# A decoder tower on one core: banks, statistics and orders around the first and last units

**Profiler page.** The page is one execution under the profiler, slowest core; times in us unless marked ns, Lnnn a source line. Parts: engine busy times, 40 slices in busy tenths (PEclk is TensorE's granted clock), DMA queues, the critical chain, the costliest instruction groups (busy, mean ns, idle before and its releaser), DMA issues.

```text
span 2640.2 us, 35093 instructions
## 1 busy us (share of the span) xinstructions
PE 2596.9 (98%) x12970; PEld 2113.9 (80%) x12970; DVE 1191.8 (45%) x3115; ACT 983.5 (37%) x2600; POOL 303.1 (11%) x254
## 2 busy tenths in 40 slices
PE   8999999999999999999999999999999999999997
PEld 6888888888877777888887877788888777778883
DVE  4444444554444344454444443445444344434444
ACT  4544444444243433324334333322423333332232
POOL 4233334332000000100000000010000000000002
PEclk9999999999999999999999999999999999999999
DMA  6466567654544334643343444363444444433432
GB/s 245 159 219 220 200 219 271 217 201 155 176 143 160 134 129 149 214 144 136 131 162 135 152 157 139 136 214 128 144 151 141 143 146 154 152 128 136 144 128 88
DMA packets 135190, 428.82 MB, mean 162 GB/s; under 512 B 15918, under 2 KB 15918, under 8 KB 135022
## 3 DMA queue, kind: packets, MB, share of 16 engines
q1 hardware_dynamic: 127488, 401.15, 43.1%
q0 software_dynamic: 7424, 25.17, 3.4%
q10 hardware_dynamic: 110, 0.26, 0.0%
HBM read 325.86 MB, written 100.66 MB: 162 GB/s over the span
## 4 chain that ended last, share of the span: by engine, by line
PE 95%; ACT 2%; DVE 1%; DMA 1%; issue 0%; POOL 0%; POOLq 0%; SPq 0%; ACTq 0%; DVEq 0%
PE fb L550 22%; PE fb L552 22%; PE fb L551 22%; PE tp L585 5%; PE sc L550 3%; PE sc L551 3%; PE sc L552 3%; PE pv L550 2%; PE sc L637 2%; PE pv L552 2%; PE pv L551 2%; PE fb L646 2%; PE sc L576 1%; PE pv L599 1%; PE fb L631 1%; PE tp L680 1%
## 5 line engine op out<-in xcount | busy, mean ns | idle before, releaser
L550 PE MATMUL fb<-xn_hi,w_both 128*128 128x512 f32 x1504 | 596.4, 397 | 1.1 <-DVE stats L1002 0.8
L552 PE MATMUL fb<-xn_hi,w_both 128*128 128x512 f32 x1504 | 587.5, 391 | 0.0
L551 PE MATMUL fb<-xn_lo,w_both 128*128 128x512 f32 x1504 | 586.2, 390 | 0.0
L550 PE MATMUL fb<-at_hi,w_both 128*128 128x512 f32 x992 | 394.2, 397 | 4.1 <-DVE hacc L997 3.8
L552 PE MATMUL fb<-at_hi,w_both 128*128 128x512 f32 x992 | 387.6, 391 | 0.0
L551 PE MATMUL fb<-at_lo,w_both 128*128 128x512 f32 x992 | 386.8, 390 | 0.0
L814 ACT ACTIVATE prob<-sc,neg_max 128x128 f32<-128x128 f32 (+3 forms) x512 | 263.0, 526 | 291.7 <-DVE neg_max L942 288.5
L550 PEld LDWEIGHTS fb<-xn_hi,w_both 128*128 128x128 f32 x1504 | 282.6, 188 | 77.0 <-issue 18.8
L997 DVE TENSOR_TENSOR hacc<-hacc,fb 128x512 f32<-128x512 f32 x256 | 175.9, 687 | 369.5 <-PE fb L552 369.3
L552 PEld LDWEIGHTS fb<-xn_hi,w_both 128*128 128x128 f32 x1504 | 282.4, 188 | 60.7
L551 PEld LDWEIGHTS fb<-xn_lo,w_both 128*128 128x128 f32 x1504 | 282.8, 188 | 57.1
(11 more groups left out here) (198 smaller groups left out, 3461.4 us busy)
## 6 DMA issues: line engine op xcount, KB each, us to landing
w_both<-qkv_halves SPq DMA_DIRECT2D x280, 512.0 KB, 3.6
w_both<-dense_halves SPq DMA_DIRECT2D x192, 512.0 KB, 4.0
qkv_halves<-w_both SPq DMA_DIRECT2D x96, 512.0 KB, 3.9
dense_halves<-w_both SPq DMA_DIRECT2D x64, 512.0 KB, 3.3
w_raw<-in_w_qkv SPq DMA_DIRECT2D x104, 256.0 KB, 4.4
w_raw<-in_w_dense SPq DMA_DIRECT2D x64, 256.0 KB, 3.5
h_rows<-hacc SPq DMA_DIRECT2D x32, 256.0 KB, 2.2
h_tok<-in_pos SPq DMA_DIRECT2D x12, 512.0 KB, 6.0
```

The source lines that it names most:

```text
L550: pe.matmul(dst, a_hi, b_hi, start=first, stop=False)
L551: pe.matmul(dst, a_hi, b_lo, start=False, stop=False)
L552: return pe.matmul(dst, a_lo, b_hi, start=False, stop=last)
```

**Starting point.**

| what | before |
|---|---|
| the profiled execution, its own time | 2642.0 us |
| its span in the profile | 2640.2 us |
| PE busy | 2596.9 us (98%) |
| DVE, ACT, POOL busy | 1191.8, 983.5, 303.1 us |
| PE busy in 0 to 55 us | 46.07 us |
| PE busy in 55 to 130 us | 70.14 of 75 us |
| PE busy in 590 to 690 us, the last unit of batch 0 | 97.27 of 100 us |
| PE busy in 690 to 770 us, the first unit of batch 1 | 79.10 of 80 us |
| PE busy in 850 to 1200 us | 350.00 of 350 us |
| PE busy in 2560 to 2595 us, the last dense jobs and statistics | 30.03 of 35 us |
| PE busy in 2595 to 2641 us, the last expert layers | 33.49 of 46 us |
| the low half of a weight tile on POOL, x168 | 215.1 us, 1297 ns each |

**Task.**

```python
h = tokens_embedded + 8 * bias + pos_emb          # (4, 512, 1024): gathers from 8 shards, edges corrected
xn = layernorm(h)                                 # over the 1024 features
q, k, v = split(xn @ w_qkv.T)                     # 32 query heads, 8 groups of keys and values, 128 wide
probs = softmax(causal(q @ k.T / sqrt(128)))      # 512 x 512 for each head
h = h + (probs @ v) @ w_dense.T
t = layernorm(h)[:, perm].reshape(-1, 16, 64)
t = gelu(t @ up) @ down                           # 16 separate heads, 64 -> 256 -> 64
h = h + t.reshape(-1, 1024)[:, unperm]
```

**Modification.** The first unit turns V after its first scores and not before them. Of the tokens' transposes X, the first six of a later batch, and of the last batch's Z the first six, go to `pv`. The statistics are taken from two feature blocks of two token blocks at a time, so a Z waits for two dense jobs and not four. A weight tile used ahead of the second unit is stored in the second batch and not in the first (20 tiles are split twice, and not 8). A weight split that would stand right ahead of a Ta comes after it. The last units have another order, and the first of the last normalisations reads the spread statistics from PSUM itself.

```diff
...
-FIRST = ("S0 N0 Q2 H0 Ta0 H1 Tb0 H2 S1 H3 E1 N1 Q3 H4 Ta1 PV0 Tb1 H5 S2 H6 E2 N2 H7 Q0 Ta2 PV1 Tb2 S3 K N3 Q1 Ta3 PV2 "
+FIRST = ("S0 vt E0 N0 Q2 H0 Ta0 H1 S1 Tb0 E1 H2 N1 Q3 H3 Ta1 PV0 Tb1 H4 S2 H5 E2 H6 N2 H7 Q0 Ta2 PV1 Tb2 S3 K N3 Q1 Ta3 PV2 "
          "Tb3 V PV3 VT")
 MID = ("S0 N0 Q2 D0 Ta0 D1 Tb0 S1 N1 Q3 D2 Ta1 D3 Tb1 S2 D4 D5 N2 D6 D7 PV0 Ta2 Q0 Tb2 S3 PV1 K N3 Q1 Ta3 "
        "PV2 Tb3 V PV3 VT")
 STATS = ("S0 N0 Q2 D0 Ta0 D1 Tb0 S1 N1 Q3 D2 Ta1 D3 Tb1 S2 D4 D5 N2 D6 D7 Z0 PV0 Z1 Ta2 Z2 Q0 Tb2 Z3 S3 Z4 PV1 K N3 "
          "Q1 Ta3 Z5 PV2 Z6 Tb3 V Z7 PV3 VT")
-MLP0 = ("S0 N0 Q2 H0 Y0 Y1 H1 Ta0 H2 Tb0 f S1 H3 E1 N1 Q3 H4 Ta1 D0 H5 Tb1 D1 H6 S2 E2 p F D2 H7 D3 N2 D4 D5 D6 D7 u0 "
+MLP0 = ("S0 N0 Q2 H0 Y0 H1 Y1 Ta0 H2 Tb0 f S1 H3 E1 N1 Q3 H4 Ta1 D0 H5 Tb1 D1 H6 S2 E2 p F D2 H7 D3 N2 D4 D5 D6 D7 u0 "
         "u1 PV0 u2 u3 Ta2 Q0 Tb2 S3 P N3 PV1 o K U0 U1 Ta3 PV2 U2 U3 Q1 Tb3 V PV3 VT")
...
          "PV1 K N3 Q1 Ta3 PV2 Tb3 V PV3 VT")
-TURN = ("S0 N0 Q2 D0 Ta0 La4 D1 Tb0 S1 N1 Lb4 Q3 Ta1 X0 D2 Tb1 X1 S2 D3 D4 N2 X2 D5 X3 D6 X4 D7 X5 PV0 X6 Ta2 X7 Tb2 S3 "
-        "PV1 Q0 N3 K Q1 Ta3 PV2 Tb3 V PV3 VT")
-LAST = ("S0 N0 Q2 D0 Ta0 D1 Tb0 S1 N1 Q3 W D2 Ta1 PV0 Tb1 S2 D3 D4 N2 D5 Ta2 PV1 Tb2 S3 D6 N3 D7 PV2 Ta3 d0 Tb3 d1 "
-        "PV3")
+TURN = ("S0 N0 Q2 D0 Ta0 La4 D1 Tb0 S1 N1 Lb4 Q3 Ta1 X0 D2 Tb1 X1 S2 D3 X2 D4 N2 X3 D5 X4 D6 X5 D7 X6 PV0 Ta2 X7 S3 Tb2 "
+        "E3 PV1 Q0 N3 K Q1 Ta3 PV2 Tb3 V PV3 VT")
+LAST = ("S0 N0 Q2 D0 Ta0 D1 Tb0 S1 N1 Q3 W D2 Ta1 PV0 Tb1 S2 D3 N2 D4 Ta2 PV1 Tb2 S3 D5 N3 D6 PV2 Ta3 D7 Tb3 d0 PV3 "
+        "d1")
 START = ("A G0 G1 G2 G3 w0 w1 w2 J0 J1 B0 B1 La0 B2 Lb0 B3 La1 J2 X0 X1 w3 Lb1 C0 B4 B5 La2 J3 X2 X3 Lb2 C1 w4 B6 B7 La3 "
-         "X4 X5 Lb3 a0 C2 a1 X6 X7 C3 a2 a3 Q0 K Q1 V VT")
-REST = "D0 D1 D2 D3 D4 Z0 Z1 D5 Z2 Z3 D6 D7 Z4 Z5 Z6 Z7 Y0 Y1"
+         "X4 X5 Lb3 a0 C2 a1 X6 X7 C3 a2 a3 Q0 K Q1 V")
+REST = "D0 D1 D2 Z0 D3 Z1 D4 Z2 D5 Z3 D6 Z4 D7 Z5 Z6 Z7 Y0 Y1"
 def unit(order, b, g):
...
                 out.append(Step("E", b, g, i))
+        elif kind == "vt":
+            out.append(Step("VT", b, g, 0))
         elif kind in ("Q", "K", "V", "VT"):
...
 def aside(s):
-    return s.b > 0 and s.kind == "H"
+    return s.b > 0 and (s.kind == "H" or s.kind == "X" and s.i < 6 or s.kind == "Z" and s.b == B - 1 and s.i < 6)
...
             place = max(place, self.at[user[m - RW]])
+            if STEPS[place + 1].kind == "Ta":
+                place += 1
             self.splits[STEPS[place]].append(m)
-        late = [self.tiles[self.tile[s] + half] for s in ALONE for half in range(2)]
+        late = [t for t, u in zip(self.tiles, user) if self.at[u] < self.at[Step("S", 0, 1, 0)]]
         self.raws = [m for m, u in enumerate(user) if u.b == 0 or u.b == 1 and self.tiles[m] in late]
...
         shift = sb("shift", [P, TT], F32)
-        stats2 = sb("stats2", [P, TT, 2, 6], F32)
+        stats2 = sb("stats2", [P, TT, 4, 6], F32)
         moments2 = sb("moments2", [P, TT, 2], F32)
...
                 elif s.kind == "Z":
-                    half, c = s.i // 4, s.i % 4
+                    f, c = 2 * (s.i // 2), 2 * (s.i % 2)
                     if c == 0:
-                        pe.wait_ge(*free(Step("D", s.b, G - 1, 4 * half + 3)))
-                    four(s, lambda j: hacc[:, 4 * half + j, c * P:(c + 1) * P])
+                        pe.wait_ge(*free(Step("D", s.b, G - 1, f + 1)))
+                    four(s, lambda j: hacc[:, f + j % 2, (c + j // 2) * P:(c + j // 2 + 1) * P])
                 elif s.kind == "Y":
...
                     act.wait_ge(job_full, full(s))
+                    if s.b == B - 1:
+                        act.wait_ge(end_scaled if s.i else end_centred, 1)
                     act.activation((rstd2 if s.i else mean2)[:, :], fb[:, bank(s), :], copy)\
...
                 elif s.kind == "Z":
-                    half, c = s.i // 4, s.i % 4
-                    dve.wait_ge(job_full, full(s))
-                    dve.bn_stats(stats2[:, c, half, :], fb[:, bank(s), :]).then_inc(bank_free[bank(s)], 1)
+                    dve.wait_ge(*filled(s))
+                    for j in range(2):
+                        ins = dve.bn_stats(stats2[:, 2 * (s.i % 2) + j, s.i // 2, :],
+                                           product_at(s)[:, 2 * P * j:2 * P * (j + 1)])
+                    ins.then_inc(free(s)[0], 1)
                     if s.i == 7:
+                        dve.wait_ge(*free(Step("Z", s.b, 0, 5)))
                         dve.wait_ge(*free(Step("Z", s.b, 0, 6)))
...
                 elif s.kind == "end P":
+                    at = end_y[:, s.i, :]
+                    means, rstds = mean2[:, :], rstd2[:, :]
+                    dve.wait_ge(end_turned[s.i], 16)
                     if s.i == 0:
+                        means, rstds = (fb[:, bank(Step("Y", s.b, 0, n)), :] for n in range(2))
+                        dve.wait_ge(job_full, full(Step("Y", s.b, 0, 0)))
+                    elif s.i == 1:
                         dve.wait_ge(*free(Step("Y", s.b, 0, 0)))
-                    at = end_y[:, s.i, :]
-                    dve.wait_ge(end_turned[s.i], 16)
-                    dve.tensor_tensor(at, end_rows[:, s.i, :], mean2[:, :], ALU.subtract).then_inc(end_centred, 1)
+                    dve.tensor_tensor(at, end_rows[:, s.i, :], means, ALU.subtract).then_inc(end_centred, 1)
                     if s.i == 0:
+                        dve.wait_ge(job_full, full(Step("Y", s.b, 0, 1)))
+                    elif s.i == 1:
                         dve.wait_ge(*free(Step("Y", s.b, 0, 1)))
                     dve.wait_ge(end_centred, s.i + 1)
-                    dve.tensor_tensor(at, at, rstd2[:, :], ALU.mult).then_inc(end_scaled, 1)
+                    dve.tensor_tensor(at, at, rstds, ALU.mult).then_inc(end_scaled, 1)
                 elif s.kind == "end O":
...
```

**After the run.** The edit saved 0.92% of the run time.

The kernel after takes 2616.57 us (median of four, 2615.59 to 2617.17), beside 2640.95 us for the kernel before on the same chip. The ratio is 0.9908 with a 95% interval of 0.9895 to 0.9920: about 24 us, or 0.9%, faster. The profiled execution took 2617.17 us.

A forecast was written before the change was run, and what follows sets the result against it. The prediction took TensorE, busy in 98% of the span, to bound the kernel. Start 4.5, last units 3.9 and end 4.0, less 1.4 at the seam, gave 11.0 us, so 2629.3 us, between 2622.0 and 2636.0.

The forecast's parts named there:

- the last units of batches 0 to 2: Last units of batches 0, 1 and 2: 1.0 us from waits for `fb`, 0.3 us from turns, 3.9 us in all.
- the cost at the seam of batches 0 and 1: Seam of batches 0 and 1: twelve more tiles split there, put at a loss of 1.4 us.
- the end: End of the kernel: shorter waits for eviction, dense jobs and spread statistics, and a shorter chain, to give 4.0 us.
- the start: Start: 3.0 us of the wait for V and 1.5 us ahead of the turned probabilities, 4.5 us in all.
- TensorE bounds the kernel: Whole kernel: TensorE busy in 98% of the span, so only its idle time at start, batches' last units and end can be won.
- the short transposes in the values' bank: Last units of batches 0 to 2: six of eight transposes in `pv` leave dense jobs `fb` nearly alone, 1.3 us each.
- the first scores fill the wait for V: Start: scores placed first cover TensorE's 3.2 us wait for the copy of V, 3.0 us taken.
- Splits behind Ta: Start: with twelve tiles' stores gone and splits moved behind Ta, 1.5 us of 2.5 us ahead of the turned probabilities.
- the 15.6 us: Seam of batches 0 and 1, strongest slower case: twelve splits delay weights or copies by 15.6 us, about 2643.5 us; slower 0.03.

**Why the prediction was wrong.**

The kernel was forecast at 2629.3 us, in 2622.0 to 2636.0, and took 2616.57 us: the side was right and the gain more than twice the 11.0 us forecast. Of the 13.8 us by which the shortening of the profiled span (24.8 us) exceeds the forecast, the last units of batches 0 to 2 make 7.17 us, a stage that the forecast left out (units 1 to 6) 3.35 us, the cost at the seam of batches 0 and 1 that didn't come 1.40 us, the end 1.17 us, the start 0.16 us and the rest 0.55 us. A unit here is the work of one batch and one key group; unit 0 is the first, unit 31 the last.

- **TensorE bounds the kernel; only its idle time can be won, and that stands at the start, in the last unit of a batch and at the end.** The first part is right: in units 10 to 14, where TensorE never waited, both traces have the same lengths within 0.02 us. The rest failed twice. Of the 24.8 us, 8.1 us came out of recorded busy time. And units 1 to 6, the middle of batch 0, gave 3.35 us: they had a wait of 0.3 us each before, and only units like 10 to 14 were without one.
- **The last units of batches 0 to 2 give 1.3 us each, 3.9 us.** This is the term that failed most. They gave 3.53, 3.77 and 3.77 us, 11.07 us, the largest part of the outcome. Two errors met. I took 1.0 us of the 1.2 us of waits for the two alternating PSUM banks (`fb`) and 0.3 us of the 1.0 us of waits for the turned probabilities, but both went entirely, with a small third one; in unit 15 that is 2.46 us of recorded idle time, 1.16 us more than forecast. And I priced a wait by its recorded idle time, which left out another 1.31 us there. A dense job's stall behind the transposes shows 0.43 us idle, but from start to start it cost 1.04 - 0.36 = 0.68 us, since the tails of the matmuls before it count as busy.
- **The cause there: the short transposes in the values' bank (`pv`).** Right in kind, but only half of it. With the transposes put back in the alternating banks, the four waits for `hacc` (the addition that empties a bank) returned and these three units took 8.13 us more. With the old order put back and the transposes left in `pv`, no dense job waited, but the units took 8.50 us more, because the product with the values waited 1.5 us for the bank that it now shares, and the next turn 0.9 us; in the new order the scores of the fourth head stand ahead of that turn. In unit 15 the new order alone saves 0.81 us, the new bank alone 1.04 us, both 3.77 us.
- **The start gives 4.5 us, 3.0 of them because the first scores fill the wait for V.** The sum is near (start and unit 0 gave 4.66 us), but by luck, as the way to it was wrong. With V turned ahead of the scores again the kernel took 2616.33 us, the same, and start and unit 0 some 1.1 us more at the same granted clock. With the twelve stores put back into the first unit (and their tiles' second split taken out of the second batch), start and unit 0 took 119.03 us, as in the kernel before: the raw weight loads then took 4.5 us to land and not 2.8 us (medians), ScalarE waits for them, and V and the exponentials wait behind ScalarE. And the new order of unit 0 brought a wait that the sum had no term for: TensorE stands idle 2.1 us until ScalarE, behind the second head's exponentials, has copied a bank out.
- **Splits behind Ta (the first half of a turn of probabilities): counted inside the first 130 us only, at part of 1.5 us.** Too small. With the splits ahead of Ta again the kernel took 2622.15 us; units 1 to 6 alone lost 3.41 us (448.70 against 445.29 us), since a stall of 0.3 us idle stood in each of them, unit 7 lost 0.59 us and unit 0 1.2 us. The waits for turned probabilities in those units were in the trace, too short each to look like anything.
- **The end gives 4.0 us.** The last unit and what follows gave 5.17 us, and the waits moved as forecast: the one for the last head's eviction fell from 2.0 us to nothing, those of the transposes for `hacc` from 1.5 to 0.3 us, the one for the normalised rows from 1.5 to 0.9 us. The wait for the statistics stayed, 2.9 and 3.1 us. Of the 5.17 us, 1.31 us are again recorded busy time. How the gain divides among the steps was not run.
- **Twelve more splits at the seam of batches 0 and 1 cost 1.4 us.** They cost nothing to be seen: the first batch's last unit took 78.36 us with them and 78.35 us without, and the units from 8 to 14 took 566.20 us, before 566.37 us. So the 15.6 us by which these splits could have held up the weights didn't come either.

The main cause of the measured outcome is that last unit of a batch: 11.07 of 24.8 us, won by the bank and the order together, but for 0.59 us that the splits behind Ta gave in the first of the three. The end (5.17 us), start and unit 0 (4.66 us, most of it by the stores) and units 1 to 6 (3.35 us, by the splits behind Ta) make up most of the rest.

**What to carry to other kernels.**

With two PSUM banks in turn, a short job between two long ones leaves the first long one's eviction no time; give the short jobs another bank, and then move them away from the work that owns that bank, since one without the other won little here. Price a stall of TensorE from start to start against the same place without a stall, and multiply by how often the unit comes: 0.3 us idle in a unit was worth 0.55 us. An early wait of an engine whose work stands in one order, such as ScalarE's for a raw weight load, is paid by everything behind it, so ask what traffic the load competes with, and what stands ahead of it in its queue, before you reorder its customers.

**What the hardware showed that was not expected.**

TensorE's clock did not fall alike in kernels with the same wait. In the kernel after, in the one with V turned early and in the one with the transposes back in the alternating banks, TensorE waits 2.1 us for line 859 in unit 0, but only in the first is the granted clock down behind it. The windows behind that wait, first in the kernel after:

```profile
82.00:85.00 3.00, 3.00 (x9) 2.31 (x8) 0.00 (x0) 0.00 (x0) 0.00 (x0) 0.52 0.00 0
```

and in the kernel with V turned early:

```profile
80.80:84.00 3.20, 3.20 (x15) 2.60 (x16) 0.85 (x3) 0.30 (x1) 0.00 (x0) 1.00 0.00 0
```

and with the transposes back in the alternating banks:

```profile
80.00:83.00 3.00, 3.00 (x15) 2.47 (x14) 0.55 (x2) 0.00 (x1) 0.00 (x0) 1.00 0.00 0
```

A granted clock of 0.52 is nearly all at the lower level, 1.2 GHz, 1.00 the higher, 2.4 GHz. The first and the third run the same steps in start and unit 0, and these took 114.18 and 111.36 us, at granted clocks of 0.94 and 0.97 up to the first scores and of 0.97 and 1.00 behind them. So 2.8 us between single profiles of the same steps go with the clock, and shares of the start are no finer than that unless the clocks agree. The kernel before had the clocks of the kernel after in both stretches (0.94 and 0.97), so the 4.66 us between them are not the clock's. Why it fell behind the wait in some kernels only, these runs don't show.
